# Routed experts in a two-layer kernel: every token through every expert, against indirect scatter into 128-slot blocks

### Which function is being tuned?

```python
# layer 0
topw, topi = jax.lax.top_k(jax.nn.softmax(xt @ router_w), 2)
g  = silu(einsum('td,edh->eth', xt, ew1)) * einsum('td,edh->eth', xt, ew3)
eo = einsum('eth,ehd->ted', g, ew2)
moe = sum(topw[:, :, None] * take_along_axis(eo, topi[:, :, None], 1), 1)
# layer 1: as above, with a weight of 0 where
keep = rank_in_expert < capacity      # counted over all 16 * 512 tokens
```

### Which lines change?

Each token is copied into two slots, one for each chosen expert. Slots lie in blocks of 128 that belong to one expert; there are 15 blocks a row in layer 0 (8 + 7) and 23 in layer 1 (8 + 15). VectorE works out slots and a table of blocks, GpSimd scatters the normalized tokens to DRAM by eight indirect DMAs, SyncE loads them as blocks, and TensorE reads for each block the expert's weights at an offset held in a register. Outputs go to DRAM and come back by eight indirect gathers, a row later, and are weighted on VectorE. Layer 0 now ranks its choices too. Blocks stand in `front_b`, among the maximum pass; the front has four PSUM banks, the bank of the sum is gone.

```diff
+def expert_steps(blocks):
+    quads, pairs = -(-blocks // 4), -(-blocks // 2)
+    for m in range(quads):
+        out.append(("disp", m))
+        if m:
+            out += [("eh", m - 1)]
+        out += [("eg", n) for n in range(2 * m, min(2 * m + 2, pairs))]
+        if m:
+            out += [("ed", m - 1)]
+    return out + [("eh", quads - 1), ("ed", quads - 1)]
...
-    front_a = [("xnT",), ("router",), ("qk",), ("split",), *[("unit", e) for e in range(LEAD[layer])]]
...
-    front_b = [("stacks",), ("v",), *units(beside, maxima_from)]
+    front_a = [("xnT",), ("router",), ("qk",), ("rank",), ("scatter",), ("split",), ("v",)]
+    front_a += [("mix", n) for n in range(3)] if layer == 0 else []
+    front_b = [("stacks",)]
+    front_b += spread(expert_steps(expert_blocks(layer, experts)), [("max", n) for n in range(len(max_pairs(heads)))])
...
-    back_a = [("maxima",)]
+    back_a = [("recall",), ("gather",)]
...
-    back_b = [("turn", groups - 1), ("attnT",)]
+    back_b = [("combine",), ("turn", groups - 1), ("experts_tok",), ("attnT",)]
...
         # SyncE
+                def table_load():                     # at the step "scatter"
+                    sp.wait_ge(table_ready, row + 1)
...
+                    sp.dma_start(table_dram, block_at[0:NBLK, :]).then_inc(table_stored, 16)
+                    sp.wait_ge(table_stored, row * 16 + 16)
+                    sp.dma_start(table[0:1, 0:NBLK], table_dram.rearrange("b o -> o b")).then_inc(table_loaded, 16)
+                def slots_load():                     # at the step "v"
...
+                    sp.wait_ge(scattered, row * 16 * 2 * NB + 16 * 2 * NB)
+                    for n, (b0, b1) in enumerate(LOADS):
+                        sp.dma_start(xs[:, b0:b1, :],
+                                     xs_dram[b0 * BLOCK:b1 * BLOCK].rearrange("(b p) c -> p b c", p=BLOCK))\
+                            .then_inc(xs_loaded[n], 16)
...
         # TensorE: transpose, gate and up, transpose, down
+                def turn_slots(m):
+                    if m == 0:
+                        pe.wait_ge(table_loaded, row * 16 + 16)
+                        stand(pe)
+                        _, offsets[:] = nc.values_load_multi_w_load_instructions(
+                            table[0:1, 0:NBLK], engines=[mybir.EngineType.PE], min_val=0, max_val=(E - 1) * 3 * P,
...
+                        mm = pe.transpose(slot.tile[:, (b % 4) * P:(b % 4 + 1) * P], xs[:, b, :], ident[:])
...
+                        mm = pe.matmul(slot.tile[:, (b % 2) * 2 * P:(b % 2 + 1) * 2 * P], xeT[:, m % 2, b % 4, :],
+                                       we_flat[:, bass.ds(offsets[b], 2 * P)], start=True, stop=True)
...
+                        mm = pe.transpose(slot.tile[:, (b % 4) * P:(b % 4 + 1) * P], hidden_e[:, m % 2, b % 4, :], ident[:])
...
+                        mm = pe.matmul(slot.tile[:, (b % 4) * P:(b % 4 + 1) * P], hiddenT[:, m % 2, b % 4, :],
+                                       we_flat[:, bass.ds(offsets[b] + 2 * P, P)], start=True, stop=True)
...
         # GpSimd
+                def scatter():
+                    pool.wait_ge(slots_ready, row + 1)
...
+                            pool.indirect_dma_start(xs_dram, bass.IndirectOffsetOnAxis(ap=slot_to[:, i, k:k + 1], axis=0),
+                                                    xn[:, i, :], None).then_inc(scattered, 16)
+                def gather():
+                    pool.wait_ge(recalled, row + 1)
+                    pool.wait_ge(eo_stored, row * 16 * QUADS + 16 * QUADS)
...
+                            pool.indirect_dma_start(got[:, i, k, :], None, eo_dram,
+                                                    bass.IndirectOffsetOnAxis(ap=slot_from[:, i, k:k + 1], axis=0))\
+                                .then_inc(gathered, 16)
...
         # VectorE: of each pair of blocks (128x256); before, two or three operations of 128x512 an expert
+                    link(dve.scalar_tensor_tensor(out=t, in0=t, scalar=1.0, in1=src[:, 0:blocks_n, 0, :],
+                                                  op0=ALU.add, op1=ALU.mult))
...
+                    dve.scalar_tensor_tensor(out=hidden_e[:, (n // 2) % 2, b:b + blocks_n, :], in0=t, scalar=0.5,
+                                             in1=src[:, 0:blocks_n, 1, :], op0=ALU.mult, op1=ALU.mult)\
+                        .then_inc(slot.taken, 1)
```

More of the change, by code:

```diff
@@ L193, in step_uses @@
         "xnT": ["xnT"], "qk": ["q", "k"], "router": ["router"], "rank": ["rank"],
-        "weights": ["weights"] + [("weight", e) for e in range(LEAD[layer])],
-        "unit": [("gate", *n), ("up", *n)] + ([("weight", *n)] if n and n[0] >= LEAD[layer] else []),
         "v": ["v"], "max": [("max", *n, side) for side in range(2)], "max_rows": ["max_rows"],
-        "rwkv_proj": ["rk", "rv", "rr"], "experts_tok": ["experts_tok"],
+        "rwkv_proj": ["rk", "rv", "rr"], "disp": [("disp", *n)], "eg": [("eg", *n)], "eh": [("eh", *n)], "ed": [("ed", *n)],
         "exp": [("exp", *n, side) for side in range(2)], "turn": [("turn", *n)], "attnT": ["attnT"], "oproj": ["oproj"], "hT": ["hT"],
@@ L216, in build_layer @@
     plan = plan_of(layer, H, E, NF)
-    by_tanh = SHAPE[layer]["beside"]
+    NBLK = expert_blocks(layer, E)
+    QUADS, PAIRS = -(-NBLK // 4), -(-NBLK // 2)
+    LOADS = [(b, min(b + 8, NBLK)) for b in range(0, NBLK, 8)]
     with ExitStack() as ctx:
@@ L273, in build_layer @@
         pri = sb("pri", [P, NB, 16])
-        first = sb("first", [P, NB, 2, 16])
+        first = sb("first", [P, NB, 2, E])
         top = sb("top", [P, NB, 4])
         expl = sb("expl", [P, NB, 16])
[L277 to L286, removed]
+        firstb = sb("firstb", [P, NB, 2, E], BF16)
+        rank = sb("rank", [P, NB, 2, E])
+        taken = sb("taken", [P, 2, E])
+        total = sb("total", [P, 2, E])
+        counts = sb("counts", [P, E])
+        blocks = sb("blocks", [P, E])
+        until = sb("until", [P, E])
+        before = sb("before", [P, E])
+        bias = sb("bias", [P, 2, E])
+        places = sb("places", [P, NB, 2, E])
+        chosen = sb("chosen", [P, NB, 2, E])
+        slot_f = sb("slot_f", [P, NB, 2])
+        slot_to = sb("slot_to", [P, NB, 2], U32)
+        slot_from = sb("slot_from", [P, NB, 2], U32)
+        w_sum = sb("w_sum", [P, NB, 2])
+        w_front = sb("w_front", [P, NB, 2])
+        w_back = sb("w_back", [P, NB, 2])
+        block_e = sb("block_e", [P, E])
+        block_n = sb("block_n", [P, 1])
+        block_at = sb("block_at", [P, 1], I32)
+        table = sb("table", [1, 32], I32)
+        xs = eo = sb("xs", [P, NBLK, C])
+        xeT = sb("xeT", [P, 2, 4, P])
+        tanh_g = sb("tanh_g", [P, 2, 2, P])
+        hidden_e = sb("hidden_e", [P, 2, 4, P])
+        hiddenT = xeT
+        got = sb("got", [P, NB, 2, C])
         experts = sb("experts", [P, NB, C])
-        sq = sb("sq", [P, NB, C])
+        sq = sb("sq", [P, NB, C], BF16)
         ssum = sb("ssum", [P, 3, NB])
@@ L434, in build_layer @@
         wide_room = probs[:].rearrange("p g u t -> p (g u t)")
[L435 to L438, removed]
+        narrow = [(earlier[:], wide_room[:, 0:P])]
+        load(wide_room[:, 0:P], a["earlier"])
+        load(block_of[:], a["block_of"])
         for n, (dst, src) in enumerate(((past_query, "past_query"), (ident_rows, "ident"))):
@@ L447, in build_layer @@
         load(ramp[:], a["ramp"])
-        for dst, src in zip((we_gate, we_up, we_down), (("ew1", "ew3", "ew2"), ("gate_w", "up_w", "down_w"))[layer]):
-            load(dst[:], a[src].rearrange("e p h -> p e h"))
+        for n, src in enumerate((("ew1", "ew3", "ew2"), ("gate_w", "up_w", "down_w"))[layer]):
+            load(we[:, :, n * P:(n + 1) * P], a[src].rearrange("e p h -> p e h"))
         if layer == 0:
@@ L601, in choice_ranks @@
                                       start=True, stop=(i == 0))
-                        for before in range(i):
-                            mm = pe.matmul(dst, onesb[:], firstb[:, before].rearrange("p k e -> p (k e)"),
-                                           start=(i == NB and before == 0), stop=(before == i - 1))
+                        for prior in range(i):
+                            mm = pe.matmul(dst, onesb[:], firstb[:, prior].rearrange("p k e -> p (k e)"),
+                                           start=(i == NB and prior == 0), stop=(prior == i - 1))
@@ L605, in choice_ranks @@
                     mm.then_inc(slot.full, 1)
[L607 to L627, removed]
+                def blocks_of(m):
+                    return range(4 * m, min(4 * m + 4, NBLK))
@@ new lines, in steps_of @@
+                we_flat = we[:].rearrange("p e n -> p (e n)")
+                def turn_slots(m):
+                    if m == 0:
+                        pe.wait_ge(table_loaded, row * 16 + 16)
+                        stand(pe)
+                        _, offsets[:] = nc.values_load_multi_w_load_instructions(
```

(165 more changed lines are left out.)

221 lines of the change are left out of this document (126 added, 95 removed).

### What does the profiler show before the change?

One profiled execution on the slowest core, in us unless ns is written; L12 is line 12 of the kernel. 1 busy time (PEld: TensorE's weight loads), 2 busy tenths in 40 slices (PEclk: granted clock), 3 DMA queues, 4 the chain that ended last, 5 costly groups with the idle time before them and its releaser, 6 DMA issues. The chain is left out here.

```text
span 3715.4 us, 48548 instructions
## 1 busy us (share of the span) xinstructions
PE 2837.6 (76%) x14276; PEld 1151.3 (31%) x14276; DVE 2269.6 (61%) x6437; ACT 1229.2 (33%) x2406; POOL 265.6 (7%) x308
## 2 busy tenths in 40 slices
PE   4767676676767678677767658888888888888887
PEld 1322232232223223223322223333333333333333
DVE  5666666666666666666666446665656655666664
ACT  1432442342244234224423413333333333333332
POOL 1110111011011011101101000000000000000000
PEclk8878887886888778788877769998999989998999
DMA  2000100010010000001000020000000000000000
GB/s 74 30 18 21 35 19 24 28 34 17 21 35 16 27 28 30 21 20 35 16 27 26 7 63 13 16 16 16 16 16 16 16 16 16 16 14 13 15 16 12
DMA packets 88214, 84.74 MB, mean 23 GB/s; under 512 B 6796, under 2 KB 81596, under 8 KB 84924
## 3 DMA queue, kind: packets, MB, share of 16 engines
q1 hardware_dynamic: 64680, 69.78, 6.1%
q10 hardware_dynamic: 23412, 13.78, 1.3%
HBM read 57.85 MB, written 25.69 MB: 22 GB/s over the span
## 5 line engine op out<-in xcount | busy, mean ns | idle before, releaser
L1115 DVE CUSTOM_DVE_ANT_0 scanned<-front,future_key 128x256 bf16<-128x256 f32 (+3 forms) x1536 | 673.1, 487 | 193.8 <-PE front L656 184.7
L867 ACT ACTIVATE probs<-back 128x512 f32<-128x512 f32 x960 | 521.3, 596 | 313.7 <-PE back L637 308.9
L656 PE MATMUL front<-k_stack,q_stack 48*128 48x256 bf16 (+7 forms) x1536 | 243.7, 363 | 418.1 <-DVE row_max L1115 254.8
L626 PE MATMUL experts_sum<-hidden_e,we_down 128*128 128x512 f32 x768 | 466.9, 693 | 4.9 <-DVE hidden_e L1100 4.9
L565 PE MATMUL front<-xnT,we_gate 128*128 128x512 f32 x768 | 449.0, 668 | 15.1 <-DVE row_max L1115 8.7
L565 PE MATMUL front<-xnT,we_up 128*128 128x512 f32 x768 | 420.8, 631 | 27.9 <-DVE row_max L1115 13.7
L686 PE MATMUL back<-q_stack,k_stack 51*128 51x384 bf16 (+7 forms) x1536 | 221.9, 339 | 184.4 <-ACT probs L867 150.3
L1088 DVE SCALAR_TENSOR_TENSOR gated_e<-gated_e,front 128x512 f32<-128x512 f32 x384 | 263.8, 687 | 139.8 <-PE front L565 103.8
L1100 DVE TENSOR_TENSOR hidden_e<-gated_e,front 128x512 f32<-128x512 f32 x384 | 261.6, 687 | 107.8 <-PE front L565 59.8
L1084 DVE SCALAR_TENSOR_TENSOR gated_e<-gated_e,front 128x512 f32<-128x512 f32 x192 | 131.3, 684 | 293.5 <-ACT gated_e L813 291.7
L656 PEld LDWEIGHTS front<-k_stack,q_stack 48*128 48x128 bf16 (+1 forms) x1536 | 70.7, 97 | 699.8 <-issue 428.6
(11 more groups left out here) (177 smaller groups left out, 3198.9 us busy)
## 6 DMA issues: line engine op xcount, KB each, us to landing
qk_scratch<-parts SPq DMA_DIRECT2D x32, 384.0 KB, 2.9
q_stack<-qk_scratch SPq DMA_DIRECT2D x32, 192.0 KB
k_stack<-qk_scratch SPq DMA_DIRECT2D x32, 192.0 KB
x_in<-in_x SPq DMA_DIRECT2D x16, 256.0 KB, 18.9
q_stack<-qk_scratch SPq DMA_DIRECT2D x32, 128.0 KB
k_stack<-qk_scratch SPq DMA_DIRECT2D x32, 128.0 KB
x_res<-in_x SPq DMA_DIRECT2D x16, 256.0 KB, 3.3
between<-x_out ACTq DMA_DIRECT2D x16, 256.0 KB, 3.7
```

What stands on the lines that cost most here:

```text
L626: pe.matmul(SUM.tile[:], we_down[:, e, :], hidden_e[:, e % 2, :], start=(e == 0), stop=last)\
L656: mm = pe.matmul(pair[side].tile[:, c * wide:c * wide + keys], q, k, start=True, stop=True)
L867: act.activation(probs[:, g % 2, 2 * q + side, :], back[use].tile[:], ACT.Exp)\
L1115: last = dve.tensor_tensor_reduce(scanned[:, side, c * (T // count):c * (T // count) + keys], src[:, c, 0:keys], future_key[:, T - keys:], ...
```

### How fast was the old version?

| | before |
|---|---|
| median of three runs | 3717.69 us |
| profiled execution: its own time, span | 3717.19 us, 3715.4 us |
| busy: TensorE, VectorE, ScalarE, GpSimd | 2837.6, 2269.6, 1229.2, 265.6 us |
| mean granted TensorE clock (share of full speed) | 0.846 |
| expert matmuls: down L626, gate and up L565, weight L565 | 466.9, 449.0, 420.8, 152.9 us |
| one VectorE multiply of an expert, 128x512 (L1088, L1100) | 687 ns |
| maximum scans on VectorE, L1115 | 673.1 us |
| store of the q and k parts, issue to landing | 2.9 us |

### Did it help?

New time over old: 1.0692, so slower.

The changed kernel takes 3977.73 us (median of four runs, 3962.72 to 3986.1) against 3719.57 us of the kernel before, measured beside it (four runs): a ratio of 1.0692, 95% interval 1.0653 to 1.073. It is slower by about 258 us.

The account below looks back on a forecast made before the run. The prediction took layer 1 as bound by TensorE (85 of 95 us a row), layer 0 by no full engine. Gains of 13 and 7 us a row made 16 x 20 = 320 us: 3400 us, 3180 to 3660 eight times in ten.

Parts of the forecast that it names:

- TensorE's saving: Matmul work of a row: experts replaced by blocks spare TensorE 26 us in layer 1 and 9 in layer 0.
- the 15 blocks: TensorE in a row of layer 0: about 1.1 us a block, 17 us for 15.
- The step that failed: Row time in both layers: after give-backs, 13 us of 26 left as gain in layer 1, 7 in layer 0.
- the wait for the stacks: SyncE's queue: stacks, for which layer 0 already waits 7.9 us, queue behind the scatter; no size of its own.
- VectorE would be relieved: VectorE: 39 and 21 expert operations become 24 and 16 of half width; relief counted in layer 0's 7 us.
- The indirect DMAs: Scatter on GpSimd: between 1 and 2.9 us each, eight take 8 to 23 us a row; 10 taken.
- The strongest way to a slower kernel: GpSimd: at 2.9 us per indirect DMA, sixteen fill 46 us a row; about 3920 us; chance of slower 0.14.
- The lower clock: TensorE while it waits: a lower clock takes some more of the saving, without a size of its own.

### Why was the prediction wrong?

**TensorE's saving was sized rightly in layer 1.** Forecast were 26 us a row in layer 1 and 9 in layer 0. Before, TensorE was busy 83.6 us in a row of layer 1, after 59.1: 24.6 less. In layer 0 it went from 95.4 to 90.3, only 5.0 less; the 15 blocks, put at 17 us, kept it busy for 22.8.

**The step that failed is the one that turned saved work into time: of the 26 and 9 us, 13 and 7 a row were to be left as gain.** It took a row to be as long as before, less the saved work, plus a few microseconds given back. Measured rows grew, by 10.5 us in layer 0 and 5.1 in layer 1 (means of 14 rows), which is 218 of the 258 us; another 19 lie at the passage between the layers and 28 before the end of the first row, while the last row is 6 us shorter. A row is paced by a loop that TensorE's work is only partly in. In layer 0 it is the last scores, then the load of the next row's q and k stacks, then the maximum pass, then the next scores: before the change SyncE held the loads until the last scores, and from the first load's issue to the pass 26.1 us went by, 24.4 after the change. In layer 1 of the changed kernel it is the blocks, the next row's x, its ranks, its scatter, then the stacks and the pass. Many of the experts had stood where such a loop leaves TensorE free. The change took them out of there, and put the blocks and the scatter into the part that the loop waits for.

**Main cause, layer 1: the wait for the stacks.** It was named in the prediction, since the stacks "now queue behind the scatter on SyncE", but it had no term of its own: it was to fit, with 10 us for the eight scatters, into the 13 of 26 us that were to be given back. It is 18.8 to 19.9 us in a row of layer 1, with TensorE and VectorE at rest, where there was none. SyncE issues the stacks' store only after the last scatter has landed, 9.8 us after VectorE had finished the parts. With the stacks' store and loads moved ahead of the scatter wait in SyncE's queue, and nothing else changed, rows of layer 1 went from 99.0 to 87.3 us and the kernel from 3977.73 to 3737.52. Moved ahead of the block loads only, still behind the scatter, they went to 94.3: so some 7 of these 11.7 us are the wait for the scatter and some 5 the block loads. At 87.3 a row is 6.6 us shorter than before the change, half of the 13 forecast; waits of 7.3 us for the stacks and 7.7 for the next row's xn (its normalized tokens) still stand in it.

**Main cause, layer 0: the place of the blocks.** The maximum pass grew from 57.5 to 70.1 us, because 15 blocks were woven into a stretch that the loop must pass through, while TensorE stood idle for 21.8 us in front of it. The prediction saw only that VectorE would be relieved there. Moving 14 of the 20 steps in which the blocks are computed to a place in front of the pass brought it to 51.9 us and the row to 129.1, and together with 8 of 30 steps in layer 1 the kernel to 3645.8 us, 2% faster than before the change. So computing routed tokens alone does pay, but only by 2% in that order. In layer 0 it then gains 1.6 us a row: in the rows read, the pass and the scores are 11.7 us shorter than before the change, and the stretch up to the stacks is 8.5 us longer.

**What was not foreseen:** the load of the next row's x stands behind the stores of expert outputs (six in layer 1) in SyncE's queue, and the last store waits for the last block. In the changed kernel it is issued at 3044.5 us, after the last block, and TensorE waits 8.0 us for xn in layer 1. Moved ahead of the stores, with nothing else changed, it gave 35 us.

**The indirect DMAs were priced about right.** Assumed were 10 us for eight; the eight scatters of a row take 12.5 us (3071.6 to 3084.1), 1.19 us each on GpSimd in the mean of all and mostly 0.3 between them. The strongest way to a slower kernel was to be 2.9 us each; that price did not come, though its consequence, a first half with "nothing else for TensorE to do", is what happened at a lower price.

**The lower clock is not the main cause; what it costs stays open.** It fell from 0.846 to 0.721, and the queue order alone gave back 240 us at 0.734. With the wait filled by matmuls whose result is overwritten the mean was 0.799 and the time 3953.97 us, 24 less; but the rise lay in the wait itself, and the scores and values of layer 1 stayed at 0.64 (0.84 before the change). The Trainium skill, "TensorE: Matmul & The Clock Gate", Part 1, says that the throttled state is the default and that activity releases it; the trace agrees, since a pair of 512 columns took 0.61 us after 19.9 us of rest and 0.39 after the filled wait.

Not tried: the stacks first and the blocks first together.

### What carries over to other kernels?

Before work is taken away, ask what it was standing in front of: if a transfer was being hidden by it, the transfer comes to light, and the replacement does best in the same place. Every new wait on an in-order queue also delays what is behind it, however unrelated; an engine that issues transfers should have the one on the critical loop ahead of those that wait for a long chain. And follow the loop from one row's buffers to the next before believing that the busiest engine sets the row.

### What did the runs show of the hardware?

- An indirect DMA of 128 tokens with 512 bytes each kept GpSimd 1.19 us (scatter) or 0.98 us (gather), about 0.3 apart, and the scatter's data landed 2.3 us after issue (median). The Trainium skill, "DMA: Bandwidth & Descriptors", "Anatomy of one DMA — SWDGE (gpsimd) path", gives about 2.0 us plus bytes over 436 GB/s; by it 64 KB would take 2.15 us (an estimate), and the trace is close to it.
- In layer 1 TensorE waited 1.9 us a row for nothing that the profile shows, just before the first block, where the offsets are loaded into registers; that the registers are what it waited for is not shown.
- With the stacks' twelve loads issued just before, the second part of the block loads (448 KB) landed in 21.0 us instead of 5.4 in layer 0, where the stacks are large (their store is 384 KB), and in 7.0 instead of 6.1 in layer 1, where they are a quarter of that. A load that waits for no other was thus slowed by the ones ahead of it; what they share is not shown.
